# Layer 1's products in three bf16 parts, one register load a batch, and shared one-hots in layer 0's second pass of a four-layer graph network

### Which function is being tuned?

```python
# layer 0
ef = concatenate([x[row], x[col], edge_attr]); h = ef @ W1 + b1
h = relu(batch_norm(h)); msgs = h @ W2 + b2
out = segment_sum(msgs, row, n) / (counts + 1)[:, None] + x
# layer 1 (src and dst with a loop at each node)
h = x @ W.T
msg = h[src] * (dinv[src] * dinv[dst])[:, None]
r = relu(segment_sum(msg, dst, n) + b)
out = (r - mean) * rsqrt(var + eps) * gamma + beta
```

### What does the change do?

Layer 1: H is split by VectorE into three bf16 parts (high, middle, low), window by window behind the projection that makes it; the adjacency blocks are copied to bf16; each fp32 product becomes three bf16 products into the same columns. The one-hots are made from bf16 inputs. The two lists of a batch's offsets stand side by side and are loaded at once. Layer 0's second pass: VectorE makes 9 of 13 one-hots, ScalarE the other four as relu(1 - |loc - col|), ahead of its copies for the pairs; TensorE loads the offsets of two batches at once. The rest of the padded offset table is set to zero once, at the start.

```diff
@@ pair_offsets and its new sibling
+def body_offsets(eng, tab, row, i, top):
+    regs = [eng.alloc_register(name=f"tile_{Memory.made}_{u}") for u in range(2 * BP)]
+    eng.load(regs, tab[row:row + 1, ds(i * (2 * BP), 2 * BP)])
+    values = [eng.snap(r, donate=True, min_val=0, max_val=top) for r in regs]
+    return values[0:B], values[BP:BP + B]
-def pair_offsets(eng, pairs, row, b):
+def pair_offsets(eng, pairs, i):
-    regs = [eng.alloc_register(name=f"pair_{Memory.made}_{u}") for u in range(BB)]
-    eng.load(regs, pairs[row:row + 1, ds(b * BB, BB)])
+    regs = [eng.alloc_register(name=f"pair_{Memory.made}_{u}") for u in range(2 * BB)]
+    eng.load(regs, pairs[0:1, ds(i * (2 * BB), 2 * BB)])
+    values = [...]
+    return values[0:BB], values[BB:2 * BB]
@@ stage_edge_sum (layer 0, second pass); BY_VECTOR = 9
+        far = m.sb("distance", [P, 2, B - BY_VECTOR, P])
         @block.vector
-                nc.vector.tensor_tensor(oh[:, h, :, :], K["col"][:, 0:P].unsqueeze(1).to_broadcast([P, B, P]),
-                                        K["loc0"][:, ds(b * B, B)].unsqueeze(2).to_broadcast([P, B, P]),
+                nc.vector.tensor_tensor(oh[:, h, 0:BY_VECTOR, :], K["col"][:, 0:P].unsqueeze(1).to_broadcast(shape),
+                                        K["loc0"][:, ds(b * B, BY_VECTOR)].unsqueeze(2).to_broadcast(shape),
                                         ALU.is_equal).then_inc(S["onehot_made"].sem, 1)
         @block.scalar
+            def batch(b, h, i):
+                for u in range(BY_VECTOR, B):
+                    nc.scalar.activation(far[:, h, u - BY_VECTOR, :], K["col"][:, 0:P], ACT.Abs, scale=-1.0,
+                                         bias=K["loc0"][:, ds(b * B + u, 1)]).then_inc(S["distance_made"].sem, 1)
+                need(act, S["distance_made"], (B - BY_VECTOR) * (b + 1))
+                need(act, S["summed"], b - 1)
+                nc.scalar.activation(oh[:, h, BY_VECTOR:B, :], far[:, h, :, :], ACT.Relu, scale=-1.0, bias=K["ones"][:, 0:1])\
+                    .then_inc(S["rest_made"].sem, 1)
+            batches(act, bodies, batch)
             act.wait_ge(S["tiles_in"].sem, 16 * PC)
         @block.tensor
-                win = offsets(pe, K["tab0"], 1, b, (NW - 1) * P)
+                if h == 0:
+                    wins = body_offsets(pe, K["tab0"], 1, i, (NW - 1) * P)
+                win = wins[h]
                 need(pe, S["onehot_made"], b + 1)
+                need(pe, S["rest_made"], b + 1)
@@ stage_nodes0: the pairs are loaded so that a batch's two lists stand side by side (two DMAs), and
+            for w in range(NW):
+                v.wait_ge(S["p_taken"].sem, S["p_taken"].n + NWP + w + 1)
+                H, high, middle, low = K["H"][:, w, :], *(K["H_parts"][:, i, w, :] for i in range(3))
+                step(nc.vector.tensor_copy(high, H))
+                step(nc.vector.tensor_tensor(rest[:, w, :], H, high, ALU.subtract))
+                step(nc.vector.tensor_copy(middle, rest[:, w, :]))
+                step(nc.vector.tensor_tensor(low, rest[:, w, :], middle, ALU.subtract))
@@ stage_gcn (layer 1)
-        blocks = m.sb("blocks", [P, 2, GB * P])
+        blocks = m.sb("blocks", [P, 2, GB * P], BF16)
-                    nc.vector.tensor_tensor(to[:, h, 0:size, :], K["col"][:, 0:P].unsqueeze(1).to_broadcast(shape),
+                    nc.vector.tensor_tensor(to[:, h, 0:size, :], K["col_b"][:, 0:P].unsqueeze(1).to_broadcast(shape),
                                             K["pair_loc"][:, ds(k * PAIRS + b * BB, size)].unsqueeze(2).to_broadcast(shape),
-                src, dst = (pair_offsets(pe, pairs, r, b) for r in range(2))
+                src, dst = pair_offsets(pe, pairs, b)
-                        last = nc.tensor.matmul(acc[:, ds(dst[k], P)], blocks[:, g % 2, u * P:(u + 1) * P], H[:, ds(src[k], F)],
-                                                start=False, stop=True, skip_group_check=True)
+                        for part in H:
+                            last = nc.tensor.matmul(acc[:, ds(dst[k], P)], blocks[:, g % 2, u * P:(u + 1) * P],
+                                                    part[:, ds(src[k], F)], start=False, stop=True, skip_group_check=True)
@@ build
-            K["pair_loc"], K["pairs"] = gcn.sb("pair_loc", [P, 2 * PAIRS]), gcn.sb("pairs", [2, PAIRS], I32)
+            K["H_parts"] = gcn.sb("H_parts", [P, 3, NW, F], BF16)
+            K["pair_loc"], K["pairs"] = gcn.sb("pair_loc", [P, 2 * PAIRS], BF16), gcn.sb("pairs", [1, 2 * PAIRS], I32)
```

More of the change, by code:

```diff
@@ L142 @@
     "onehot_made": "one-hot matrices of a group or batch",
+    "distance_made": "distances of a tile's local nodes from the columns, by scalar",
+    "rest_made": "one-hot matrices of a batch's last tiles, by scalar",
     "onehot_turned": "transposed, in PSUM",
@@ L571, in _ @@
                            allow_small_or_imprecise_dtypes=True).then_inc(S["iota_made"].sem, 1)
+            nc.gpsimd.memset(K["tab0"][:, :], 0)
             nc.gpsimd.memset(K["X"][:, NW - 1:NWP, :], 0.0).then_inc(zeroed.sem, 1)
@@ L1176, in offsets @@
     return [eng.snap(r, donate=True, min_val=0, max_val=top) for r in regs]
-def pair_offsets(eng, pairs, row, b):
+def body_offsets(eng, tab, row, i, top):
     Memory.made += 1
-    regs = [eng.alloc_register(name=f"pair_{Memory.made}_{u}") for u in range(BB)]
-    eng.load(regs, pairs[row:row + 1, ds(b * BB, BB)])
-    return [eng.snap(r, donate=True, min_val=0, max_val=(NW - 1) * P) for r in regs]
+    regs = [eng.alloc_register(name=f"tile_{Memory.made}_{u}") for u in range(2 * BP)]
[3 more added lines that the diff above has]
+def pair_offsets(eng, pairs, i):
+    Memory.made += 1
+    regs = [eng.alloc_register(name=f"pair_{Memory.made}_{u}") for u in range(2 * BB)]
+    eng.load(regs, pairs[0:1, ds(i * (2 * BB), 2 * BB)])
+    values = [eng.snap(r, donate=True, min_val=0, max_val=(NW - 1) * P) for r in regs]
+    return values[0:BB], values[BB:2 * BB]
 def clear_acc(nc, K, psum):
@@ L1428 @@
 HALF_OUT = 3 * 512
+BY_VECTOR = 9
 def stage_edge_sum(nc, S, top, d, K):
@@ L1454, in onehot @@
             def onehot(b, h):
+                shape = [P, BY_VECTOR, P]
                 need(v, S["summed"], b - 1)
-                nc.vector.tensor_tensor(oh[:, h, :, :], K["col"][:, 0:P].unsqueeze(1).to_broadcast([P, B, P]),
-                                        K["loc0"][:, ds(b * B, B)].unsqueeze(2).to_broadcast([P, B, P]),
+                nc.vector.tensor_tensor(oh[:, h, 0:BY_VECTOR, :], K["col"][:, 0:P].unsqueeze(1).to_broadcast(shape),
+                                        K["loc0"][:, ds(b * B, BY_VECTOR)].unsqueeze(2).to_broadcast(shape),
                                         ALU.is_equal).then_inc(S["onehot_made"].sem, 1)
@@ L1491, in _ @@
             clear_acc(nc, K, acc)
+            wins = None
             def batch(b, h, i):
-                win = offsets(pe, K["tab0"], 1, b, (NW - 1) * P)
+                nonlocal wins
+                if h == 0:
+                    wins = body_offsets(pe, K["tab0"], 1, i, (NW - 1) * P)
+                win = wins[h]
                 need(pe, S["onehot_made"], b + 1)
+                need(pe, S["rest_made"], b + 1)
                 need(pe, S["messages_made"], b + 1)
@@ L1519, in stage_nodes0 @@
         pl = m.ps("locs_psum", [P, 2, 512])
+        rest = m.sb("H_rest", [P, NW, F])
         block = m.block()
@@ L1533, in _ @@
             sp.dma_start(shift[:, :], d["L0_gnn_beta"].rearrange("(f o) -> f o", o=1)).then_inc(S["weights_in"].sem, 16)
-            sp.dma_start(K["pairs"][:, :], d["pairs"]).then_inc(S["pairs_in"].sem, 16)
-            sp.wait_ge(S["pairs_in"].sem, 16)
+            by_batch = K["pairs"][:, :].rearrange("o (b r t) -> o b r t", r=2, t=BB)
+            for r in range(2):
+                sp.dma_start(by_batch[:, :, r, :], d["pairs"][r:r + 1, :].rearrange("o (b t) -> o b t", t=BB))\
+                    .then_inc(S["pairs_in"].sem, 16)
+            sp.wait_ge(S["pairs_in"].sem, 32)
         @block.scalar
@@ L1606, in stage_gcn @@
         n, groups = PAIRS // BB, BB // GB
-        H, pairs = K["H"][:, :, :].rearrange("p w f -> p (w f)"), K["pairs"]
+        H, pairs = [K["H_parts"][:, i, :, :].rearrange("p w f -> p (w f)") for i in range(3)], K["pairs"]
         slots, loc, tab = K["slots1"], K["loc1"], K["tab1"]
```

### Where does the old version spend its time?

How to read it: one execution, slowest core, us unless ns; L and a number is a source line. 1 busy time by engine, 2 the same in 40 slices (tenths; PEclk the granted TensorE clock), 3 DMA queues, 4 the chain that set the end, 5 groups by cost and what they waited for, 6 DMA issues and landing times. The chain is left out here.

```text
span 7912.9 us, 99497 instructions
## 1 busy us (share of the span) xinstructions
PE 4076.1 (52%) x24003; PEld 3550.8 (45%) x24004; DVE 3750.5 (47%) x8553; ACT 965.3 (12%) x2035; POOL 4735.0 (60%) x4987
## 2 busy tenths in 40 slices
PE   1045936656586777566666433334333335555554
PEld 0033725555575776366666333333333333554553
DVE  8999766666696555543333222222222222332333
ACT  2000002222202333111111000000000001111111
POOL 4777767777600000277777577775777773776772
PEclk6555556666697889666666766667666665777776
DMA  3200013333471110222322323224223222223222
GB/s 84 65 2 2 2 21 106 107 109 106 97 239 49 3 3 2 91 52 52 51 52 51 103 52 50 53 52 101 52 53 51 52 52 43 59 59 51 59 59 26
DMA packets 571348, 469.59 MB, mean 59 GB/s; under 512 B 454787, under 2 KB 471257, under 8 KB 571287
## 3 DMA queue, kind: packets, MB, share of 16 engines
q0 software_dynamic: 158192, 275.72, 16.3%
q1 hardware_dynamic: 404167, 140.32, 7.4%
q10 hardware_dynamic: 8928, 52.83, 1.7%
HBM read 351.86 MB, written 116.52 MB: 59 GB/s over the span
## 5 line engine op out<-in xcount | busy, mean ns | idle before, releaser
L1854 POOL DMA_INDIRECT Y_rows<-scratch_Y,rows x2496 | 2372.6, 951 | 2003.3 <-DMA scratch_Y<-Y_window 1232.7
L1975 PE MATMUL acc<-onehot,Y_rows 128*128 128x128 f32 x3328 | 678.4, 395 | 930.8 <-DMA Y_rows<-scratch_Y,rows 930.8
L1975 PEld LDWEIGHTS acc<-onehot,Y_rows 128*128 128x128 f32 x3328 | 652.8, 304 | 949.2 <-issue 949.2
L2077 POOL DMA_INDIRECT T_rows<-scratch_T,rows x832 | 791.3, 951 | 354.6 <-issue 267.4
L1907 DVE TENSOR_SCALAR onehot<-col,loc,edge_weight 128x128 f32<-128x128 f32 x2496 | 668.0, 366 | 640.3 <-PE acc L1975 640.1
L1256 POOL DMA_INDIRECT Q_rows<-scratch_Q,rows x806 | 764.5, 948 | 267.4 <-issue 223.5
L857 POOL DMA_INDIRECT scratch_rec<-scatter_recs,scatter_rows x782 | 772.3, 988 | 250.4 <-issue 231.4
L1408 PE MATMUL psum_h<-PN,onehotT 128*128 x1612 | 519.2, 463 | 410.9 <-ACT attr_termsT L1363 212.3
L1975 PE MATMUL acc<-Y_rows,onehot 128*128 128x128 f32 x1664 | 337.8, 393 | 720.4 <-DMA Y_rows<-scratch_Y,rows 720.4
L1975 PEld LDWEIGHTS acc<-Y_rows,onehot 128*128 128x128 f32 x1664 | 325.0, 303 | 733.3 <-issue 733.3
L1408 PEld LDWEIGHTS psum_h<-PN,onehotT 128*128 128x128 f32 x1612 | 421.4, 320 | 474.3 <-issue 437.8
(11 more groups left out here) (416 smaller groups left out, 6748.7 us busy)
## 6 DMA issues: line engine op xcount, KB each, us to landing
scratch_c<-c_gamma ACTq DMA_DIRECT2D x62, 832.0 KB
c_in<-scratch_c SPq DMA_DIRECT2D x62, 832.0 KB, 4.4
Y_rows<-scratch_Y,rows POOLq DMA_INDIRECT x2496
scratch_Y<-Y_window SPq DMA_DIRECT2D x75, 512.0 KB, 2.6
slots<-scratch_rec SPq DMA_DIRECT2D x1638, 2.0 KB
T_rows<-scratch_T,rows POOLq DMA_INDIRECT x832
attr<-scratch_rec SPq DMA_DIRECT2D x832, 8.0 KB
Q_rows<-scratch_Q,rows POOLq DMA_INDIRECT x806
```

The lines of the kernel that those rows point to most:

```text
L1854: nc.gpsimd.indirect_dma_start(rows[:, h, u, :], None, table, bass.IndirectOffsetOnAxis(ap=idx[:, h, u:u + 1], axis=0))\
L1975: added = nc.tensor.matmul(ps[:, ds(win[u], P)], stay, move, start=False, stop=True, skip_group_check=True)
L2077: nc.gpsimd.indirect_dma_start(rows[:, h, u, :], None, table, bass.IndirectOffsetOnAxis(ap=idx[:, h, u:u + 1], axis=0))\
```

### How long did it take before?

| what | value |
|---|---|
| median of the runs | 7909.38 us (7902.74 to 7918.78) |
| the profiled execution | 7914.59 us, span 7912.9 us |
| layer 0's second pass: TensorE's matmuls | 2193.6 to 2419.3 us, busy 197.5 us |
| layer 0's second pass: ScalarE, local nodes of pairs | 22 x 515 ns, 9.4 us busy |
| layer 1: TensorE's products | 2511.3 to 3172.7 us, busy 438.9 us |
| layer 1: TensorE idle before its adjacency matmuls | 175.5 us, of it issue 174.1 us |
| granted clock, 2300 to 2400 us | 1.00 |
| granted clock, 2600 to 2700 us | 0.88 |
| landing of one 832 KB load in the second pass | 4.4 us |

### Did it help?

Slower: a run takes 2.4% more time than it did.

| kernel | median | runs | ratio to before, 95% interval |
|---|---|---|---|
| before, beside the change | 7906.06 us | 4 | |
| with the change | 8092.63 us | 4 | 1.0237, 1.0221 to 1.0253 |

The change makes the kernel 2.4% slower, 187 us. The spans of the profiled executions are 7912.9 us before and 8090.8 us after, 178 us apart, and nearly all of it lies in layer 1.

A forecast was written before the change was run, and what follows sets the result against it. It took layer 1 as bound by TensorE's groups and the idle time between batches, layer 0's second pass by VectorE. 7909 - 45 (layer 1 net) - 8 (second pass) + 2 (split of H) = 7858 us, range 7770 to 7975.

The forecast's parts named there:

- The step that failed: Layer 1's bf16 products: partly hidden register instructions make a group 1.37 us instead of 1.24, losing 45 us.
- The strongest way to the other side: Layer 1: register instructions fully exposed, load costs by register; loses 116 us, wins back 40, ends at 7980 us.
- the second step that failed: Layer 1's joined register load saves 0.8 us a batch and some batches keep the full clock: together 90 us.
- 15 us gained and 7 lost: Layer 0's second pass: moved one-hots gain 15 us over 62 batches; ScalarE's later pair copies leave net 8 us.
- The split of H: Splitting H into bf16 parts hides under the projection but for 2 us.

### Why was the prediction wrong?

Forecast were 7858 us, within 7770 to 7975, and 0.65 for faster. Measured were 8092.63 us, 187 us slower than before and outside the range. **The main cause is the instruction stream of TensorE in layer 1: each of the three bf16 products that replace one fp32 product reads and writes at register offsets and carries a register instruction of its own, and a stream of such products goes at 124 to 139 ns each, where the bf16 array work takes 57 at the full clock.** With two of the three products moved to fixed columns, and all matmuls kept, the kernel took 7860 us; with one moved, 7954 us; with none, 8093 us; with fp32 products again and the rest of the change kept, 7861 us.

- *Where it is bound.* The forecast said that a group of layer 1 (four pairs) took 1.24 us, with ScalarE's copy just inside it, and that the array's part would fall from 240 to 171 ns a pair. Both were about right (236 ns before). But with two products at fixed columns the group took 1.17 to 1.25 us and TensorE waited 0.19 us for ScalarE: three bf16 products have no gain to offer there even when the register instructions are hidden.
- *The step that failed.* The forecast counted the register instruction at its booked 55 ns, took 57 + 55 = 112 ns a product as the worst case, chose 1.37 us a group between that and half of it hidden (95 ns a product, a third of the 55 hidden), and put 45 us on it. The trace with the change shows 133 ns a product at the full clock and 1.69 to 1.83 us a group. Against the same kernel with fp32 products, the loss is 231 us, or 0.66 us in each of 352 groups, five times the term; 50 us of it are longer idle time before the batches. The booked length of such an instruction is not its cost: where nothing is queued ahead, its weight load starts 95 to 109 ns after it, and the next one behind the matmul. The trace before the change already had this: there, too, the register instructions of a group start 133 ns apart, ahead of the fp32 products that hid them, and 0.23 + 12 x 0.133 = 1.83 us would have been the group's estimate. The strongest way to the other side, 7980 us, named this mechanism but sized it by the same 112 ns.
- *The joined load, the second step that failed.* The forecast gave the joining of a batch's two register loads 0.8 us a batch and some clock, 90 us. A load of 32 registers takes 2.13 us and one of 16 takes 1.10, so the joined load is only 0.08 us shorter than the two it replaces. Cutting the load in two again cost 17 us, 0.20 us a batch. With fp32 products the joined load, the split of H and the rest together gained 52 us, mostly by the clock: with idle times of 1.67 and 2.00 us the granted clock was 0.99, where 2.25 us was followed by matmuls at half of it (0.60 in place of 0.39 us for four). With three bf16 products even this clock gain is absent, with the idle times at 2.20 and 2.56 us and the granted clock at 0.77.
- *The clock is not the cause.* A low clock, 0.77 against 0.89, looks like one. But with the change, a batch's third group takes 1.83 us at the full clock and 1.83 us at the low one, and its first 1.72 and 1.75 us: the register instructions follow each other mostly at 124 to 139 ns in both. The Trainium skill, "TensorE: Matmul & The Clock Gate", section "Wait — 56ns, not 53.3ns?", says that the sequencer runs at 1.2 GHz whatever the array does, and that matmuls of 128 columns start 55.6 or 106.7 ns apart at the two clocks. The trace agrees: 56 and 107 ns between the adjacency matmuls at the two levels (2.4 and 1.2 GHz), and register instructions at the same spacing at either.
- *Layer 0's second pass.* The forecast saw 15 us gained and 7 lost. The matmuls of the pass took as long as before, 225.3 against 225.7 us, and with this part of the change alone the kernel took 7910.90 against 7913.44 us, ratio 1.0001. VectorE, whose one-hots fell from 1916 to 1356 ns, then waited 30.4 us for TensorE. The forecast had set TensorE's part at its 3.2 us of matmuls a batch and left out the register load for each pair of batches, 2.13 us, which begins when the pair before has been issued. In 29 of 31 pairs the next matmul starts 0.45 or 0.49 us after that load ends. The profile names ScalarE's one-hots as the wait (31.6 us), but those of the batch in question had been ready for 3.05 us or more; ScalarE's own 108.7 us of waiting for TensorE cost nothing. This is read from the trace; no run took the joined load out of this pass. ScalarE's copies for the pairs, moved behind its batches, cost less than forecast: the next stage's first matmuls came 1.3 us later.
- *The split of H.* The forecast put 2 us on it. VectorE takes 1.18 us a window (2508.63 to 2509.81 us), the projection took about 0.9 before, so it doesn't hide quite; layer 1's first product came 7.3 us later, of which 1.3 from the stage before.
- *bf16 one-hots.* Not counted on, and nothing came: 2293 ns before, 2292 ns after. The Trainium skill, "VectorE: DVE Perf Modes", section "What auto-detection actually checks", asks that every tensor be 16 bits wide with step ±1 for the faster two-source mode; by that rule the broadcast input, which has step 0, keeps these out, and the trace agrees.

### What carries over to other kernels?

Before splitting one matmul into several smaller ones, count what TensorE's instruction stream needs for each: at register offsets a product needed 124 to 139 ns of it here, which one fp32 product of 236 ns hid, and which three bf16 products of 171 ns together did not. Measure an instruction's cost by the spacing of its starts, not by its booked length, and where it is hidden now: the spacing stood in the trace before the change. When a view names who ended a wait, look whether that work had long been done. A gap between matmuls can cost twice, by itself and by the clock behind it: 14 us less idle time came with 42 us less product time, though no run changed the idle time alone.

### What did the runs show of the hardware that was not expected?

- A register load on TensorE takes 1.10 us for 13 or for 16 registers and 2.13 us for 32, in every kernel here.
- The register instruction of a bf16 product is booked at 46 to 60 ns, but in a stream of such products it recurs mostly after 124 to 139 ns, at either level of the clock. At the low level the matmuls can still start 107 ns apart for a while, from instructions issued ahead.
- The first matmul of a batch in layer 0's second pass starts 0.45 to 0.49 us after the register load that it needs.
- In the stretch shown with two products at fixed columns the clock stayed high behind idle times of 1.91 and 2.30 us (0.40 us for the four adjacency matmuls), while 2.25 us was followed by the low level before the change (0.60 us). What decides there was not settled.
